# Order of TensorE's work inside one step of the attention pipeline of a small ViT tower

### What does this kernel compute?

```python
for i in range(DEPTH):                       # DEPTH = 4
    h = _ln(x, attn_ln_g[i], attn_ln_b[i])
    q, k, v = jnp.split(h @ Wqkv[i], 3, axis=-1)
    q, k, v = (to_heads(q), to_heads(k), to_heads(v))
    a = jax.nn.softmax(jnp.einsum('bhqd,bhkd->bhqk', q, k) * scale, axis=-1)
    o = jnp.einsum('bhqk,bhkd->bhqd', a, v)
    o = o.transpose(0, 2, 1, 3).reshape(Bsz, -1, HEADS * DH)
    x = x + o @ Wo[i] + bo[i]
    h = _ln(x, ff_ln_g[i], ff_ln_b[i])
    x = x + gelu(h @ W1[i] + b1[i]) @ W2[i] + b2[i]
```

### What was edited?

Only TensorE's list for the attention is laid out anew. Before, a step did `hidden` (in steps 11 to 13), variance, `attention_out`, `mixed`, `scores`, `keys`, `tokens`. Now a step does `keys`, `tokens`, variance, `attention_out`, `scores`, `mixed` and then `hidden`. The lags are as they were, so each step treats the same chunks; what each stage computes and what it waits for, and the lists of the other engines, are unchanged.

```diff
-                diagonal((2, keys), (2, tokens), (3, scores), (6, mixed), (7, attention_out), (8, mlp_variance),
-                         (11, lambda c: hidden(c) if c < 3 else None))
+                for step in range(2, NCH + 8):
+                    for lag, stage in ((2, keys), (2, tokens), (8, mlp_variance), (7, attention_out), (3, scores), (6, mixed)):
+                        if 0 <= step - lag < NCH:
+                            stage(step - lag)
+                    if 0 <= step - 11 < 3:
+                        hidden(step - 11)
```

### Where does the old version spend its time?

How to read it: one execution, slowest core, us unless ns; L and a number is a source line. 1 busy time by engine, 2 the same in 40 slices (tenths; PEclk the granted TensorE clock), 3 DMA queues, 4 the chain that set the end, 5 groups by cost and what they waited for, 6 DMA issues and landing times.

```text
span 403.9 us, 12259 instructions
## 1 busy us (share of the span) xinstructions
PE 319.5 (79%) x5300; PEld 269.5 (67%) x5300; DVE 226.5 (56%) x580; ACT 253.1 (63%) x575; POOL 40.7 (10%) x61
## 2 busy tenths in 40 slices
PE   2759899995688788887797886987877977758894
PEld 2659798984577676676676775766867666644672
DVE  2996966774686413876125863248651357644505
ACT  3348899895466566665565664766655766417665
POOL 4210000000211100111000110001120002220000
PEclk9879999999799999999899999999998999968998
DMA  8999988600000000000000000000000000000001
GB/s 326 432 430 407 373 313 326 238 2 0 2 3 2 3 2 2 2 3 2 2 2 2 2 3 2 2 2 2 3 3 2 2 0 3 3 3 0 3 2 55
DMA packets 4549, 29.92 MB, mean 74 GB/s; under 512 B 784, under 2 KB 1808, under 8 KB 2320
## 3 DMA queue, kind: packets, MB, share of 16 engines
q1 hardware_dynamic: 4496, 29.14, 18.3%
HBM read 28.57 MB, written 0.56 MB: 72 GB/s over the span
## 4 chain that ended last, share of the span: by engine, by line
PE 59%; ACT 17%; DVE 17%; issue 5%; DMA 2%; SPq 0%; DVEq 0%
PE ps L955 7%; PE ps L908 6%; PE ps L769 5%; PE ps L781 4%; PE ps L973 4%; PE ps L947 4%; ACT arena L635 3%; PE ps L926 3%; PE ps L963 3%; DVE x L1149 3%; PE ps L983 3%; PE ps L889 2%; PE ps L353 2%; DVE arena L1016 2%; PE ps L438 2%
## 5 line engine op out<-in xcount | busy, mean ns | idle before, releaser
L781 PE MATMUL ps<-arena,wp 128*64 128x128 f32 x768 | 50.2, 291 | 11.2 <-DMA arena<-in_x 8.4
L781 PEld LDWEIGHTS ps<-arena,wp 128*64 128x64 f32 x768 | 45.8, 147 | 12.9 <-DVE wp L1007 10.9
L635 ACT ACTIVATE arena<-arena 128x3072 f32<-128x3072 f32 x16 | 44.2, 2761 | 13.2 <-DMA arena<-in_x 13.0
L908 PE MATMUL ps<-hp,mu_all 128*128 128x136 f32 x256 | 38.8, 294 | 0.0
L1149 DVE SCALAR_TENSOR_TENSOR x<-ps,bo_c,x 128x136 f32<-128x136 f32 x32 | 11.5, 359 | 47.8 <-PE ps L955 47.8
L1180 POOL TENSOR_TENSOR pn<-arena,ri 128x272 f32<-128x272 f32 x32 | 20.8, 649 | 173.2 <-DVE ri L1140 173.2
L1016 DVE TENSOR_TENSOR arena<-arena 128x1536 f32<-128x1536 f32 x16 | 28.1, 1756 | 15.3 <-ACT arena L635 15.0
L955 PE MATMUL ps<-arena,vo_all 128*128 128x136 f32 x256 | 34.9, 279 | 0.0
L908 PEld LDWEIGHTS ps<-hp,mu_all 128*128 128x128 f32 x256 | 32.7, 193 | 2.8
L955 PEld LDWEIGHTS ps<-arena,vo_all 128*128 128x128 f32 x256 | 32.0, 190 | 0.0
L728 ACT ACTIVATE arena<-ps 128x272 f32<-128x272 f32 x64 | 22.2, 402 | 14.0 <-PE ps L947 14.0
(11 more groups left out here) (188 smaller groups left out, 646.3 us busy)
## 6 DMA issues: line engine op xcount, KB each, us to landing
arena<-in_x SPq DMA_DIRECT2D x16, 1536.0 KB, 8.7
pt<-in_pk SPq DMA_DIRECT2D x1, 1280.0 KB, 13.8
pk<-in_pk SPq DMA_DIRECT2D x1, 642.0 KB, 9.9
pk<-in_pk SPq DMA_DIRECT2D x1, 606.0 KB, 7.5
out<-arena SPq DMA_DIRECT2D x8, 68.0 KB, 1.7
hp<-in_pk SPq DMA_DIRECT2D x1, 408.0 KB, 3.2
hp<-in_pk SPq DMA_DIRECT2D x1, 384.0 KB, 8.0
wimg<-x SPq DMA_DIRECT2D x2, 4.2 KB, 1.9
```

Source lines behind the costliest of these rows:

```text
L635: act.activation(sqp[:, q % 2, :], xin[:, q % RING, :, :].rearrange("p k n -> p (k n)"), ACT.Square).then_inc(s["squares"], 1)
L781: mm = pe.matmul(ps_patch(c)[64 * f:64 * f + 64, :], wp[:, HALF * h2 + j, :], xin[:, q % RING, j, f * PC:(f + 1) * PC], start=(h2 == 0 and ...
L908: mm = pe.matmul(ps_u[:, hd // 2, hd % 2 * CC:(hd % 2 + 1) * CC], mu_all[:, l, hd * 128:hd * 128 + 128], hp[:, c * CP:(c + 1) * CP, 0:TOK] ...
```

### How fast was the old version?

| | before |
|---|---|
| median of the runs | 408.41 us |
| the profiled execution's own time | 405.62 us |
| its span, first to last instruction | 403.9 us |
| TensorE busy | 319.5 us (79%) |
| VectorE busy | 226.5 us (56%) |
| ScalarE busy | 253.1 us (63%) |
| GpSimd busy | 40.7 us (10%) |
| mean granted TensorE clock | 0.953 of full speed |

### What was predicted before the run?

TensorE sets the attention's pace before the change; after it, a ring through VectorE and ScalarE was to set it. Per layer 6.8 + 4.8 + 2.5 = 14 us, over four layers 56 us, giving 464 us (444 to 481).

### What happened to the run time?

Slower: a run takes 19.5% more time than it did.

The kernel after took 487.36 us (median; 484.81 to 487.98). Its ratio to the kernel before is 1.195, with a 95% interval from 1.185 to 1.204: it is slower by 79 us. Both profiled executions agree with that: the span grew from 403.9 to 485.7 us, by 81.8 us.

The account below looks back on a forecast made before the run.

Parts of the forecast that it names:

- the ring: Attention: keys, scores, VectorE's maximum and difference, exponential, two copies, next keys stop overlapping and run one after another.
- Its rival: Attention: copies land before keys need them, a step loses about 0.4 us, some 30 times: 398 us; chance of faster 0.03.
- TensorE's part: Full step, from keys to the end of the projection: 2.57 us.
- a falling clock: TensorE's granted clock falling in the new waits would add to the 464 us; no size given.
- The other part: Full step, behind the projection over VectorE and ScalarE to the end of the second copy: 3.85 us.
- forecast 4.2: Filling step of the attention: 4.2 us instead of 2.54.
- The predicted 56 us: Loss over the attention of all four layers, at 14 us per layer.
- 1.7 forecast: Filling steps: 1.7 us more in each of four steps per layer, 6.8 us together.
- 2.4 forecast: Full steps: 6.4 instead of 4.06 us, 2.4 us more in each of two steps per layer.
- 2.5 had been estimated: Where keys have run out, the projection waits for the copy of the mixed values: 2.5 us net per layer.
- the forecast 14: Loss per layer in the attention: 6.8 + 4.8 + 2.5 = 14 us.

### Why the change made the kernel slower, and by more than was predicted

**The main cause.** The change made the kernel slower (487.4 against 408.2 us) because its early keys wait for ScalarE. The keys of a step need ScalarE to have copied the keys and transposes of the chunk before out of the PSUM region (TensorE's output memory) that they share. On ScalarE those copies stand behind the exponential, and the exponential needs scores that TensorE now issues after the keys of the same step. So each step runs through TensorE, VectorE, ScalarE and back with nothing to overlap it. After the change TensorE waited 62.0 us for the copy of the transposes, in 28 waits, where it had not waited there at all. Moving the two copies to the front of ScalarE's step, and nothing else, took the kernel from 487.4 to 409.6 us, so it is the order on ScalarE together with the early keys that closes the ring. With only the keys and transposes moved forward the kernel took 495.9 us; with only the scores moved ahead of the mixed values 403.3 us.

**The direction and the mechanism were right.** The prediction of 464 us (444 to 481) rested on this ring, and said that the copies would come too late for the keys. Its rival, copies in time and 398 us, fell. The rival's price was too hopeful as well: 0.4 us gained some 30 times is 12 us, which gives 396 us and not 398, and with the copies really brought in time the kernel took 409.6 us.

**The step that failed: the sum was made at the full clock.** The prediction added up a full step (one with every stage) from two parts, TensorE's work from the keys to the end of the projection, and the way over VectorE and ScalarE back to the next keys. It took TensorE's part from the trace before, where the clock was 1.00 throughout this attention, and named a falling clock as something that "would add", with no term for it. In a full step after the change (209.02 to 216.82 us), TensorE needed 4.02 us from the start of the keys to the end of the projection (213.04), against the 2.57 us put in. The other part, from there over VectorE and ScalarE to the next keys, took 3.78 us against the 3.85 us put in. Thus the way over VectorE and ScalarE was sized to 0.07 us, and TensorE's part was off by 1.45 us in one step. Among the filling steps (the first of a layer, without a projection) the granted clock was 1.00 in the first, which took 4.22 us (forecast 4.2), and 0.50 in a later one, which took 5.64 us with 3.22 instead of 1.79 us of TensorE's work. The later step is 1.42 us longer and TensorE's work in it 1.43 us: in the ring nothing overlaps that work, so the slower clock is paid in full.

**The size of that term.** With products of the identity put into the waits, the ring stayed, the clock of the second layer's attention was 1.00 instead of 0.80, and the kernel took 456.7 us: 30.7 us less than with the change alone, and 50.8 us more than before in the runs taken together with it (405.9 us). So the loss is about 50 us of ring and 30 us of clock. The predicted 56 us was a sound size for the first and had nothing for the second.

**The terms of the ring at the full clock.** The kernel with the added products, whose clock held, tests the sum term by term. In the second layer its seven steps from keys to keys took 2.40, 4.25, 4.21, 4.22, 4.24, 6.08 and 6.42 us; in the kernel before they took 2.43, 2.53, 2.53, 2.60, 3.71, 4.06 and 4.05. The first projection falls into the fifth of these steps there (169.35 to 173.06 us):

```profile
169.35 1.20 PE L908 MATMUL ps<-hp,mu_all 128*128 128x136 f32 x8
```

The keys moved from the end of a step to its start. So counted from keys to keys, the second step with the new order holds the same other stages as the first with the old one, the third the same as the second, and so on. Steps with the same stages compared, the four filling steps lost 1.64 to 1.82 us each (1.7 forecast) and the two full ones 2.37 and 2.36 (2.4 forecast). What is left, the first step with its keys alone and all that comes from the last keys on, took 23.51 us against 21.91 for the same work before: 1.6 us, where 2.5 had been estimated for the steps without keys. So only this last term was off at the full clock, and the sum, 13.2 us in the layer, stands against the forecast 14.

**What the harmless half gains.** The scores fill 0.40 of the 0.66 us wait before the mixed values, and a full step takes 3.66 instead of 4.06 us. The gain of that half alone, 0.8% (0.2% to 1.3%), is less than the 10 us that the rival gave it. The wait is shortened only in the steps that have both stages: over the whole kernel it fell by 6.9 us, from 17.9 us in 28 waits to 11.0 us in 24. And 2.8 us of that came back in other waits for ScalarE, of the scores for the copy of the keys (10.0 to 11.7 us) and of the variance for the copy of the mixed values (6.1 to 7.2 us).

**What stays open.** With ScalarE's copies first, the kernel is still 0.9% slower than before. In the second layer this is 0.77 us. The steps with the same stages are 0.92 us shorter together (16.94 against 17.86 us); the first step with its keys alone and all from the last keys on are 1.69 us longer (23.60 against 21.91). The keys' first wait of 1.08 us and the two waits of 0.95 us for the copy of the mixed values lie in that part. That these waits are the whole of it was not tested. A second PSUM region for the keys, which would open the ring from the other side, was not tried, as the attention's stages take up all eight banks.

### What carries over to other kernels?

When a stage is moved within one engine's list, follow its buffer round the other engines' lists: if the copy that frees the buffer stands behind work that depends on something now issued after that stage, the pipeline has become a ring, and its step is the sum of its parts. And when a forecast opens waits on TensorE, its own work has to be priced at both levels of the clock: here the durations from the fully clocked trace left out about 30 of the 79 us.

### What did the runs show of the hardware that had not been expected?

The prediction had named a falling clock, but without a price. TensorE's granted clock fell from 1.00 to 0.50, its lower level of 1.2 GHz, though no wait in the second layer's attention was longer than 2.63 us; in the step before the fall it had worked 1.79 us of 4.22 us. Filled with products that nobody reads (4.22 us busy of 4.22), a filling step kept 1.00. In the kernel before, with 30.49 us busy in 39.77, the clock was 1.00 as well. The Trainium skill, "TensorE: Matmul & The Clock Gate", section "HAM oscillation — how this bites in real kernels", describes a loop whose matmuls take less time than the waits for DMA between them, and which is throttled anew in every turn. The trace agrees in that eight instructions of the keys took 2.15 us, then 1.17, then 2.15 again within one layer's attention (at 196.05, 201.93 and 216.82 us), and that the clock was 1.00 in the denser steps behind it (11.69 us busy of 16.51). It differs in that the waits here are for copies by ScalarE and not for DMA.
